# A graph network's setup: the edge arrays are loaded on ScalarE's queue from the start, and the row gathers and the node product's store stand in the ranks' stage

## The edit

Storage for everything the setup needs is made before the first stage (`room_for_edges`), so that loads can be issued at once. ACT, not SP, issues the loads of the edge arrays, at the head of the first stage, once DVE has padded the tiles' last rows: the raw arrays in 112 + 15 rows and the tail, then the ranks' inputs, then `src_i`. `zeros` is made in the first stage. The stage of `load_edges` is gone. The row list (`list_rows`) comes before the ranks' stage, and the node product too. The 49 gathers are POOL's work in the ranks' stage, and there the store of the node product is issued by SP ahead of the ranks, in 112 + 13 rows. The two subtractions of the times, POOL's before, are DVE's. The fields of the gathered rows are a stage of their own behind it (`fields_of_rows`), their operations unchanged.

```diff
+    sem = lambda name: g.forever.enter_context(nc.semaphore(name))
+    kept = lambda name, shape, dt=F32: keep.enter_context(g.sbuf(name, shape, dt))
+    sb = lambda name, shape, dt=F32: early.enter_context(g.sbuf(name, shape, dt))
+    g.rows_gathered, g.raw_padded, g.raw_in = sem("rows_gathered"), sem("raw_padded"), sem("raw_in")
+    g.win_in, g.src_in, g.xa_stored = sem("win_in"), sem("src_in"), sem("xa_table_stored")
+    t["src_i"], t["zeros"] = kept("src_i", [P, S + 1, K], I32), kept("zeros", [P, 26 * W])
...
+    edges = {key: sb(key + "_raw", [SLOTS, g.row_run], F32 if key == "len" else I32) for key in ("src", "dst", "len")}
+    edges["win_raw"], edges["win_time"] = sb("win_raw", [S, P * K], I32), sb("win_time", [S, P * K])
+    edges["dst_i"] = sb("dst_i", [P, S, K], I32)
+    edges["row_i"], edges["base"] = sb("row_i", [SLOTS, NW], I32), sb("base", [SLOTS, NW])
+    edges["got"] = sb("edges_got", [SLOTS, NW, 3 * KR])
+    edges["xa"] = sb("xa_sb", [P, NB, C])
...
+def pad_edge_arrays(dve, g, edges):
+
+    last = slice(SLOTS - 32, SLOTS)
+    dve.memset(edges["src"][last, :], 0).then_inc(g.raw_padded, 1)
+    dve.memset(edges["dst"][last, :], 1 << 20).then_inc(g.raw_padded, 1)
+    dve.memset(edges["len"][last, :], 0.0).then_inc(g.raw_padded, 1)
+    dve.memset(g.t["src_i"][:, g.S, :], 0)
...
+def load_edge_arrays(act, g, edges):
+
+    ins, E, L = g.ins, g.E, g.row_run
+    full = E // L
+    of = {"src": ins["src"], "dst": ins["dst"], "len": ins["edge_weight1"].rearrange("n o -> (n o)")}
+    act.wait_ge(g.raw_padded, 3)
+    for key in ("dst", "src", "len"):
+        for a, b in ((0, 112), (112, full)):
+            act.dma_start(edges[key][a:b, :], of[key][a * L:b * L].rearrange("(p n) -> p n", n=L)).then_inc(g.raw_in, 16)
+        act.dma_start(edges[key][full:full + 1, 0:E - full * L], of[key][full * L:E].unsqueeze(0)).then_inc(g.raw_in, 16)
+    act.dma_start(edges["win_raw"][:], ins["dst"].rearrange("(s n) -> s n", n=P * K)).then_inc(g.win_in, 16)
+    act.dma_start(edges["win_time"][:], ins["edge_weight"].rearrange("(s n) -> s n", n=P * K)).then_inc(g.win_in, 16)
+    act.dma_start(edges["dst_i"][:], ins["dst"].rearrange("(s p k) -> p s k", p=P, k=K)).then_inc(g.win_in, 16)
+    act.dma_start(g.t["src_i"][:, 0:g.S, :], ins["src"].rearrange("(s p k) -> p s k", p=P, k=K)).then_inc(g.src_in, 16)
...
+            pool.memset(t["zeros"][:], 0.0).then_inc(pool_step, 1)
+            pool.wait_ge(pool_step, 5)
...
+            load_edge_arrays(act, g, edges)
             act.wait_ge(squared, 1)
...
+            pad_edge_arrays(dve, g, edges)
             dve.wait_ge(pool_ready, 5)
...
-            sp.dma_start(raw[:], ins["dst"].rearrange("(s n) -> s n", n=L)).then_inc(loaded, 16)
-            sp.dma_start(time[:], ins["edge_weight"].rearrange("(s n) -> s n", n=L)).then_inc(loaded, 16)
-            sp.dma_start(dst_i[:], ins["dst"].rearrange("(s p k) -> p s k", p=P, k=K)).then_inc(loaded, 16)
+            for a, z in ((0, 112), (112, P)):
+                sp.dma_start(g.xa.rearrange("(p j) c -> p j c", p=P)[a:z], edges["xa"][a:z, :, :]).then_inc(g.xa_stored, 16)
             sp.wait_ge(ready, 1)
...
+            sp.wait_ge(g.xa_stored, 32)
...
-            for j in range(2):
-                pool.wait_ge(rounded, j + 1)
-                pool.tensor_tensor(x, x, parts_of(j), ALU.subtract).then_inc(taken, 1)
+            for w in range(NW):
+                pool.sem_inc(tick, 1)
+                pool.indirect_dma_start(out=edges["got"][:, w, :], out_offset=None, in_=g.edge_rows[:, :],
+                                        in_offset=bass.IndirectOffsetOnAxis(ap=edges["row_i"][:, w:w + 1], axis=0))\
+                    .then_inc(g.rows_gathered, 16)
 
         @block.scalar
         def _(act):
-            act.wait_ge(loaded, 48)
+            act.wait_ge(g.win_in, 48)
...
+            dve.wait_ge(rounded, 1)
+            dve.tensor_tensor(x, x, parts_of(0), ALU.subtract).then_inc(taken, 1)
             dve.wait_ge(turned, 1)
             link(dve.tensor_reduce(t["edges_bad"][:], flag_ps[0:1, 0:S], AX, ALU.max))
             dve.tensor_scalar(sorted_f[:], t["edges_bad"][:], -1.0, 1.0, ALU.mult, ALU.add).then_inc(sorted_known, 1)
+            dve.wait_ge(rounded, 2)
+            dve.tensor_tensor(x, x, parts_of(1), ALU.subtract).then_inc(taken, 1)
...
-            sp.wait_ge(padded, 3)
-            for key in ("dst", "src", "len"):
-                sp.dma_start(raw[key][0:full, :], of[key][0:full * L].rearrange("(p n) -> p n", n=L)).then_inc(loaded, 16)
-                sp.dma_start(raw[key][full:full + 1, 0:tail], of[key][full * L:E].unsqueeze(0)).then_inc(loaded, 16)
             sp.wait_ge(laid, 3)
...
+            act.wait_ge(g.raw_in, 9 * 16)
...
-            pool.wait_ge(stored, 16)
-            pool.wait_ge(listed, 1)
-            for w in range(NW):
-                pool.sem_inc(tick, 1)
...
+            link(dve.tensor_scalar(row_i[:], before[:], -1.0, None, ALU.add))
+    g.clear_semaphores()
...
+def fields_of_rows(g):
...
+            dve.wait_ge(g.rows_gathered, 16 * NW)
...
-    with ExitStack() as ph:
-        xa = sb(ph, "xa_sb", [P, NB, C])
-        node_linear(g, "xa", x, [(t["Wn1_node"], t["L0_gnn_bn1"], xa)])
-        to_table(g, [(g.xa, xa)])
-    g.clear_semaphores()
     fast_l0(g)
...
-                windows(g, first)
-                g.clear_semaphores()
-                load_edges(g, first, False)
-                g.clear_semaphores()
-                rows_of_windows(g, first)
+                with ExitStack() as early:
+                    load_and_lay_out(g, ctx, room)
+                    split_weights(g)
+                    g.clear_semaphores()
+                    list_rows(g)
+                    node_linear(g, "xa", g.t["x_sb"], [(g.t["Wn1_node"], g.t["L0_gnn_bn1"], g.edges["xa"])])
+                    g.clear_semaphores()
+                    windows(g)
+                    g.clear_semaphores()
+                    fields_of_rows(g)
                 first_layer(g, first)
                 slot_terms(g)
```

More of the change, by code:

```diff
@@ L1442, in _ @@
         def _(act):
[L1443 to L1444 removed]
+            act.wait_ge(g.raw_in, 9 * 16)
+            act.copy(table[:, :, 2 * KR:3 * KR], edges["len"][:].rearrange("p (r k) -> p r k", k=KR)).then_inc(laid, 1)
         @block.tensor
```

122 lines of the change are left out of this document (60 added, 62 removed).

## What the kernel has to compute

```python
# src, dst: (103125,) int32; edge_attr_64: (E, 64); edge_weight, edge_weight1: one number per edge
# layer 0: edge features through two products, gated by the edge's time; one product with the
#          gathered node row; summed at the destination
ef = relu(edge_attr @ We1 + be1) @ We2 + be2
ef = ef * sigmoid(ts @ Wt + bt)
combined = concatenate([x[row], ef], axis=1)
msg = relu(combined @ Wn1 + bn1) @ Wn2 + bn2
out = segment_sum(msg, col, num_segments=N) + x
# layer 1: attention over the edges, with a bias and a cutoff from the edge's length
attn = (einsum('ehd,ehd->eh', q[row], k[col]) / sqrt(HD) + edge_bias) * cut(edge_length)
out = segment_sum(softmax_over(row)(attn) * v[col], row) @ Wo.T + bo
# layer 2: x @ w_self.T + b_self + mean over neighbours @ w_neigh.T + b_neigh
# layer 3: symmetric-normalised graph convolution, then mish
x = layernorm(x + layer(x))   # after each of the four
```

## The kernel as it stood

| | |
|---|---|
| median of three runs | 3695.84 us (3691.2 to 3708.05) |
| the profiled execution | 3686.56 us, of it span 3684.8 us |
| busy in the span | PE 2798.7 us (76%), DVE 2145.7 (58%), ACT 1404.1 (38%), POOL 2199.7 (60%) |
| granted TensorE clock, mean | 0.854 |
| DMA queues | SP's (q1) 196.98 MB, 16.0% of 16 engines; POOL's (q0) 57.04 MB, 7.0% |

### One profiled run, no edit

One profiled execution on the slowest core, in us unless ns is written; L12 is line 12 of the kernel. 1 busy time (PEld: TensorE's weight loads), 2 busy tenths in 40 slices (PEclk: granted clock), 3 DMA queues, 4 the chain that ended last, 5 costly groups with the idle time before them and its releaser, 6 DMA issues. The chain is left out here.

```text
span 3684.8 us, 62999 instructions
## 1 busy us (share of the span) xinstructions
PE 2798.7 (76%) x19436; PEld 2042.6 (55%) x19436; DVE 2145.7 (58%) x4031; ACT 1404.1 (38%) x2839; POOL 2199.7 (60%) x1928
## 2 busy tenths in 40 slices
PE   0004899999999999994249999999999999945680
PEld 0002555555555555553248787787788778742440
DVE  2113666666666666642616766777776776763417
ACT  1001444444444444442214544545554554530100
POOL 1052788878778888873047877877787787700000
PEclk9997999989899999997657988888898887887795
DMA  1211222222222222221041222212212121105160
GB/s 47 53 32 63 64 63 64 63 62 63 60 63 64 64 61 64 63 64 42 10 133 67 78 75 76 90 63 79 87 70 83 75 90 63 55 18 184 35 219 18
DMA packets 185461, 256.62 MB, mean 70 GB/s; under 512 B 93833, under 2 KB 148266, under 8 KB 184092
## 3 DMA queue, kind: packets, MB, share of 16 engines
q1 hardware_dynamic: 113292, 196.98, 16.0%
q0 software_dynamic: 71968, 57.04, 7.0%
HBM read 217.35 MB, written 35.66 MB: 69 GB/s over the span
## 5 line engine op out<-in xcount | busy, mean ns | idle before, releaser
L1973 POOL DMA_INDIRECT xa_got<-xa_table,xa_slot x825 | 1009.5, 1224 | 325.7 <-issue 204.6
L2427 POOL TENSOR_SCALAR from_src<-src_row,part 125x512 bf16<-125x512 bf16 (+1 forms) x325 | 487.0, 1499 | 311.3 <-DMA dst_row<-cell_rows 171.4
L2432 POOL TENSOR_SCALAR from_dst<-dst_row,half 128x512 bf16<-128x512 bf16 (+1 forms) x325 | 484.4, 1491 | 0.0
L2327 DVE TENSOR_TENSOR prod<-k_ps,q_cell 128x512 f32<-128x512 f32 (+1 forms) x325 | 214.1, 659 | 434.5 <-PE k_ps L2180 291.1
L2265 ACT ACTIVATE hid<-len_ps,L_gnn_be 128x512 f32<-128x512 f32 (+1 forms) x325 | 215.9, 664 | 615.3 <-PE len_ps L2162 615.0
L2220 PE MATMUL sum_bank<-msg,to_src_f 128*125 128x136 f32 x2450 | 430.4, 326 | 0.0
L2191 PE MATMUL bias_ps<-L_gnn_We_T,hid 128*128 128x8 f32 x2450 | 373.7, 278 | 0.0
L2220 PEld LDWEIGHTS sum_bank<-msg,to_src_f 128*125 128x125 f32 x2450 | 367.8, 220 | 0.0
L2191 PEld LDWEIGHTS bias_ps<-L_gnn_We_T,hid 128*128 128x128 f32 x2450 | 362.7, 226 | 4.7 <-issue 4.7
L1808 ACT ACTIVATE msg<-xa_got 125x384 f32<-125x384 f32 x275 | 143.7, 523 | 472.7 <-DVE xa_got L1902 470.9
L1896 DVE SCALAR_TENSOR_TENSOR efT<-ef_ps,L_gnn_be,gateT 128x375 f32<-128x375 f32 x275 | 166.2, 604 | 244.9 <-PE ef_ps L1711 244.8
(11 more groups left out here) (359 smaller groups left out, 4943.6 us busy)
## 6 DMA issues: line engine op xcount, KB each, us to landing
counts_in<-counts_dram SPq DMA_DIRECT2D x50, 784.0 KB, 4.6
ea<-in_edge_attr_dram SPq DMA_DIRECT2D x275, 93.8 KB
src_row<-cell_rows SPq DMA_DIRECT2D x25, 896.0 KB, 4.4
dst_row<-cell_rows SPq DMA_DIRECT2D x25, 896.0 KB, 6.2
counts_dram<-tally SPq DMA_DIRECT2D x25, 784.0 KB, 3.3
src_row<-cell_rows SPq DMA_DIRECT2D x25, 672.0 KB, 4.1
dst_row<-cell_rows SPq DMA_DIRECT2D x25, 672.0 KB, 5.5
xa_got<-xa_table,xa_slot POOLq DMA_INDIRECT x825, 3.3
```

Of the source, the lines that this page charges most:

```text
L1973: pool.indirect_dma_start(out=xa[:, k, :], out_offset=None, in_=g.xa[:, :], in_offset=bass.IndirectOffsetOnAxis(ap=xa_slot[:, k:k + 1], ax ...
L2427: pool.tensor_scalar(from_src[(b + c) % 2][:, 0:wide(c)], src_row[0:P, span(c)], t["part1"][0:P, 0:1], None, ALU.is_equal).then_inc(src_re ...
L2432: pool.tensor_scalar(from_dst[b][:, span(c)], dst_row[:, span(c)], t["half1"][:, 0:1], None, ALU.is_equal).then_inc(dst_ready, 1)
```

## A guess before measuring

Setup stages waiting on transfers with engines idle bound the changed part; the new stage chain put the loop's start 149.9 us earlier, so 3686.56 became 3536.7, plus 4.6 for unprofiled runs: 3541 us, range 3524 to 3562.

## On the chip

The kernel now needs 3.7% less time.

The changed kernel took 3559.53 us (median of 4 runs, 3550.74 to 3568.08), the kernel before 3693.52 us on the same chip (median of 4, 3685.7 to 3708.05). The ratio is 0.963, with a 95% interval of 0.959 to 0.967: 3.7% faster. That is 18.5 us more than the 3541 forecast, inside the range of 3524 to 3562. The profiled execution took 3564.5 us, 27.8 more than the 3536.7 that the sum gave for it.

A forecast was written before the change was run, and what follows sets the result against it.

The forecast's parts named there:

- (1): Load stage and split of the weights: with ACT issuing 13 loads beside SP's, it grows by 5 us (0 and +20 kept).
- (2): Row list stage, its inputs long there: POOL iota 0.3 us, then 10.12 us to the end of `row_i`.
- (3): Stage boundary with semaphore clears between row list and node product: 1.75 us, called an upper price.
- (4): Node product ahead of the ranks' stage: 13.65 us, then a boundary, ending at 81.95 us.
- (5): Ranks' stage with 49 gathers: POOL ends it, 0.5 us start plus 61.13 us of gathers; with its boundary, 145.3 us.
- (6): Fields on DVE behind the gathers: 21.19 us and a boundary, ending at 168.3 us, the new 323.15.
- rival (A): Load stage: ACT's small pieces hold up x or ACT itself, +20 us instead of +5, giving 3556 us; chance 0.12.
- the bound of 36 to 41 us for the square root: Load stage: expected sign that ACT's square root starts at 36 to 41 us, with x landing last.
- Rival (B): Ranks' stage: gathers slower beside DVE's work, up to +31 us if held for each instruction's length, 3572 us; chance 0.10.
- the prediction's own sign for (B): Ranks' stage: gathers 1.5 us apart or more would show them slowed beside DVE's work; 1.25 us apart was expected.
- Rival (D): Loop stage: granted clock falls to 0.82 from 0.93, adding 159 us, 3700 us and slower than before; chance 0.03.
- Rival (E): Ranks' stage ends on its reload, slowed beside the gathers, not on POOL: +5 us, 3546; chance 0.64 together with the forecast.

## Review

### Why the prediction came out as it did

The code path was read right: each removed wait is gone, the stages stand in the order of the sum, and the loop is the same. Three terms were too small by more than their neighbours made up, which is why the time is 18.5 us above the forecast. That it still lies inside the range, 2.5 us below the upper end, has luck in it: the same kernel's later median of 3573.28 us lies outside. By the steps of the prediction:

| step | expected | measured | difference |
|---|---|---|---|
| (1) row list starts | 59.4 (54.38 + 5) | 64.06 | +4.7 |
| (2), (3) to the node product | 12.17 | 11.49 | −0.7 |
| (4) node product and boundary | 15.40 | 14.68 | −0.7 |
| (5) stage of the ranks to the last gather's end | 61.63 | 75.22 | +13.6 |
| (5) boundary behind it | 1.75 | 5.31 | +3.6 |
| (6) fields and boundary | 22.94 | 22.34 | −0.6 |

They sum to the 19.8 us between the expected 173.3 and the measured 193.10 (19.9 by the rounded differences). The remaining 8 of the 27.8 between sum and profile stand behind the setup, inside what that part varies by.

**Step (1) missed, by its size.** The reason that I gave against rival (A), "ACT has 30 us", was wrong: ACT was through with its other loads at 8.35 and then stood 35.73 us in one issue. I had priced a piece load by its transfer, some 10 us, and the nearest row for the issuer's stall was the 9.84 us of `firsts`; two in a row on one queue, beside SP's loads, cost 35.73. The late issue was removed in one run and the square root came 4.8 us sooner, which shows that half. The other half, the last load 4.7 us later, is a step that the prediction had at the wrong place: it let x share its DMA engines for a part of its way, but from x's issue to the last landing it was as long as before, and x was issued later, SP's issues ahead of it being held beside ACT's loads. Had it been the bytes alone, the prediction's 11 us for them (10.2 with 402.8 KB an array, in the profile's units) would have been too much. Rival (A) was thus half true, +9.7 on its scale of 20, and the bound of 36 to 41 us for the square root was passed.

**Step (5) missed, and this is most of it.** Rival (B) had the mechanism and got 0.10. I took 17 ns for each gather from the loop, saying that "the loop's row is the same kind of instruction". The gathers are, but what stands beside them is not, and the median hid the difference. Most of DVE's time in the loop goes to instructions with one input in PSUM, up to 2.54 us long, which hold nothing; its one long instruction with both inputs in SBUF, the scan of 1.1 us, runs once for each group of 64 nodes, and the gathers under it are the ones that reach the maximum of 1969 ns in the earlier trace rows. In the ranks' stage the scan, two comparisons and the two subtractions, of 2 to 4 us each, all have both inputs in SBUF. What a hold costs is the rest of one such instruction, so where the inputs lie, and then the length, was the thing to compare. By the prediction's own sign for (B), gathers 1.5 us apart or more, (B) came: they were 1.53 apart from start to start. The measured 13.2 us lie between my 1 and the upper bound of 31, and the three largest holds (3.55, 3.03 and 2.13 us) are those of the scan and of the two subtractions. The change itself had put the subtractions on DVE; they were priced at nothing, as room in DVE's chain, with a length of 4.5 us each (measured 3.32); that they cost POOL instead was not asked. The sum by the rule that the prediction took from the Trainium skill, "SBUF — State Buffer" (section "Who interferes with whom"), +3 us for the short conversions, was nearer than mine, and also short, as it left out the instructions with two inputs.

**The boundary behind the gathers** had been read from the earlier trace rows, where DVE starts 0.5 us after the last gather. There DVE waits for the gathers in the same stage; now a stage's end stands between, and that is 5.31 us. The step took 1.75 us, the price of a boundary behind compute alone, for one behind transfers, and held the landing for hidden in it. Of the excess, landing and the boundary behind transfers are shown; the last 1.8 us only go with the gathers.

**What held.** List_rows, the node product, the fields and the other boundaries were each within 0.7 us; ranks' work was hidden under POOL (its last DVE memset ended at 141.02, the gathers at 165.45), with the DMA share at 0.40 as expected; the node product's stores cost nothing; the subtractions' place on DVE is right, as the run with them on POOL shows. Rival (D) did not occur: the loop ran at 0.92 although the clock granted stood at 0.50, the lower level, through the whole stage of the ranks. Rival (E) did not either.

### What to carry to other kernels

When POOL's own gathers are moved beside DVE's work, price them by the DVE instructions there that copy in SBUF or take both inputs from it: a gather that begins under one is held to its end, so a long one costs nearly its length and many short ones little, while one with an input in PSUM cost nothing at 2.5 us. Look for the longest gather of a row, not its median. A transfer in tiny pieces that is issued while another such is under way is charged to the engine that issues it (3.64 to 35.73 us here, 0.28 by itself), so it belongs on an engine and at a moment with nothing to do behind it, and not ahead of the one instruction that a stage ends on. Price a stage's end by what its last work is: behind POOL's gathers it took 4 to 5 us here, behind the last packet of other transfers 2.3, behind compute 1.0 to 1.2.

### What the runs showed of the hardware

- An issue can hold its engine for far longer than its bytes need: 35.73 us for 402.8 KB in 60-byte pieces right behind another such load, 9.98 behind one on idle queues, 3.64 behind one that was probably still under way, 0.28 for the same transfer when none was under way. The Trainium skill, "DMA: Bandwidth & Descriptors" (section "Issuing engines are not separate DMA queues"), calls issue time usually small beside the transfer; here one issue held ScalarE's square root for 4.8 us.
- Loads on one queue can hold the other queue's issuer too: with ACT's loads in 127 rows, while the DMA share was only 0.11 (12 to 30 us) and 0.12 (30 to 50), SP issued x at 53.24 us instead of 22.56. With them in 112 and 15 rows, SP's issue of one bias still took 3.61 us instead of 0.34.
- POOL and DVE hold each other in both directions: the scan of 4.05 us took 8.61 beside a subtraction on POOL, and the gather of 0.94 took 4.50 beside the scan. An instruction of 2.54 us with one input in PSUM held no gather.
